# An attention kernel's work reordered at the last block of each head, and its row sums inverted head by head in the long blocks

**Trace summary.** How to read it: one execution, slowest core, us unless ns; L and a number is a source line. 1 busy time by engine, 2 the same in 40 slices (tenths; PEclk the granted TensorE clock), 3 DMA queues, 4 the chain that set the end, 5 groups by cost and what they waited for, 6 DMA issues and landing times.

```text
span 1182.3 us, 18304 instructions
## 1 busy us (share of the span) xinstructions
PE 1094.1 (93%) x5076; PEld 821.7 (70%) x5076; DVE 853.7 (72%) x1628; ACT 584.5 (49%) x1094; POOL 343.6 (29%) x287
## 2 busy tenths in 40 slices
PE   6899989899999898999989999999998788999998
PEld 3688757676787576677766766887676446676686
DVE  6578758774877587757766875777587658888866
ACT  3266636553756465546645554666465422332212
POOL 2544116310431154024214511341130014444421
PEclk8899999999999999999999999999998899999999
DMA  7246656663655565726574755376455662233032
GB/s 244 72 83 148 127 101 106 153 120 71 152 114 118 97 141 112 140 60 147 117 137 78 152 115 104 84 151 123 88 101 98 126 173 58 68 73 83 30 92 79
DMA packets 396487, 131.06 MB, mean 111 GB/s; under 512 B 332924, under 2 KB 385660, under 8 KB 396380
## 3 DMA queue, kind: packets, MB, share of 16 engines
q1 hardware_dynamic: 393692, 124.98, 50.8%
q10 hardware_dynamic: 2688, 4.84, 1.2%
HBM read 52.17 MB, written 2.10 MB: 46 GB/s over the span
## 4 chain that ended last, share of the span: by engine, by line
PE 39%; DVE 28%; issue 12%; ACT 10%; DMA 5%; SPq 3%; POOL 2%; DVEq 1%; ACTq 0%; POOLq 0%
DVE p L1099 7%; PE ps L1315 6%; PE ps L1317 6%; PE ps L1316 6%; DVE rows L1078 5%; ACT p L766 4%; PE ps L1421 3%; PE ps L1422 3%; PE ps L1423 3%; ACT rows L752 3%; DVE znib L1226 3%; DMA pt_odd<-p 3%; PE ps L1434 2%; POOL wo_lo L597 2%; PE ps L1436 2%
## 5 line engine op out<-in xcount | busy, mean ns | idle before, releaser
L1099 DVE SCALAR_TENSOR_TENSOR p<-rows,inv_up,p 128x128 f16<-128x128 f32 (+7 forms) x256 | 245.7, 988 | 86.5 <-ACT p L766 85.3
L752 ACT ACTIVATE rows<-rows,low 128x128 f32<-128x128 f32 (+7 forms) x256 | 197.7, 773 | 206.1 <-DVE low L1078 205.7
L1078 DVE CUSTOM_DVE_ANT_0 rows<-ps,sdist,consts 128x128 f32<-128x128 f32 (+7 forms) x256 | 200.7, 810 | 38.8 <-PE ps L1317 37.2
L586 POOL TENSOR_SCALAR w_hi<-w_raw 128x512 fp32r<-128x512 f32 x72 | 57.3, 796 | 583.4 <-DMA w_raw<-w_qkv_dram 583.4
L766 ACT ACTIVATE p<-rows,inv_up 128x128 f16<-128x128 f32 (+7 forms) x256 | 184.9, 768 | 70.6 <-DVE inv_up L1092 68.0
L1315 PE MATMUL ps<-k_hi,q_hi 128*128 128x512 f32 (+4 forms) x384 | 144.7, 377 | 16.5 <-DVE low L1078 13.6
L1315 PE MATMUL ps<-h_hi,w_hi 128*128 128x512 f32 x320 | 132.4, 414 | 19.4 <-DVE v_bound L1032 8.7
L1316 PE MATMUL ps<-k_lo,q_hi 128*128 128x512 f32 (+4 forms) x384 | 133.4, 347 | 0.0
L1317 PE MATMUL ps<-k_hi,q_lo 128*128 128x512 f32 (+4 forms) x384 | 133.3, 347 | 0.0
L1316 PE MATMUL ps<-h_lo,w_hi 128*128 128x512 f32 x320 | 128.9, 403 | 0.0
L1317 PE MATMUL ps<-h_hi,w_lo 128*128 128x512 f32 x320 | 128.9, 403 | 0.0
(11 more groups left out here) (141 smaller groups left out, 2122.1 us busy)
## 6 DMA issues: line engine op xcount, KB each, us to landing
w_raw<-w_qkv_dram SPq DMA_DIRECT2D x72, 256.0 KB, 3.2
wo_raw<-w_o_dram SPq DMA_DIRECT2D x8, 1024.0 KB, 5.8
wmod<-w_mod_dram ACTq DMA_DIRECT2D x4, 1024.0 KB, 8.1
q<-gate_q_dram SPq DMA_DIRECT2D x40, 64.0 KB, 2.2
q<-up_q_dram SPq DMA_DIRECT2D x40, 64.0 KB, 3.5
qd<-down_q_dram SPq DMA_DIRECT2D x10, 256.0 KB, 3.2
x<-x_dram SPq DMA_DIRECT2D x8, 256.0 KB, 3.9
wv_raw<-w_qkv_dram SPq DMA_DIRECT2D x8, 256.0 KB, 3.4
```

The source lines that it names most:

```text
L752: nc.scalar.activation(e, e, ACT.Exp, scale=-1.0, bias=low[:, i % 2, g:g + 1], accum_out=rowsum[:, i % 2, g:g + 1]).then_inc(exp_done, 1)
L1078: dve.tensor_tensor_reduce(out=halves(row_of(h, w), nb), in0=ps[:, bank:bank + nb, 0:wb], in1=halves(sdist[:, S - w:S], nb), scale=consts[ ...
L1099: dve.scalar_tensor_tensor(out=pair_of(h, w, 2 * w), in0=row_of(h, w), scalar=inv_up[:, i % 2, g:g + 1], in1=pair_of(h, 0, w), op0=ALU.mul ...
```

**Starting point.**

| | before |
|---|---|
| median of 3 runs | 1179.97 us (1179.97 to 1184.84) |
| profiled execution | 1184.11 us, its span 1182.3 us |
| PE busy | 1094.1 us (93%) |
| DVE busy | 853.7 us (72%) |
| ACT busy | 584.5 us (49%) |
| POOL busy | 343.6 us (29%) |
| mean granted clock of TensorE | 0.975 |
| 70 to 960 us of the span: PE / DVE / ACT busy | 835.9 / 632.4 / 497.7 us |
| chain that ended last | PE 39%, DVE 28%, issue 12%, ACT 10%, DMA 5% |

**Reference program.**

```python
h = _layernorm(x) * (1 + ca) + sa                    # x: 1024 tokens x 512
qkv = h @ w_qkv                                      # 32 query heads, 8 key/value heads, D = 128
scores = einsum('bqhgd,bkhd->bhgqk', q, k) * D ** -0.5
bias = where(rel >= 0, -slopes * sqrt(rel), -inf)    # causal
attn = softmax(scores + bias)
x = x + ga * (einsum('bhgqk,bkhd->bqhgd', attn, v).reshape(B, S, NH * D) @ w_o)
h = _layernorm(x) * (1 + cb) + sb
x = x + gb * ffn(h)                                  # GPTQ 4-bit weights, 512 -> 1376 -> 512, silu gate
```

**Modification.** At the last block of a head the four scores of the next head's first block and the second half of its k projection come before the attend of the last block, and DVE and ACT work in that order as well. The first two v projections of a pair move from the start of its unit 0 to the end of the unit before (for the first pair, ahead of the loop). The bound of the next pair's v is computed at unit 12, before that unit's output product, where it was computed after it (TensorE) and in unit 13 (DVE). The load of the next pair's v weights is issued before the transposes of block 7. In blocks with many keys each row sum is inverted alone (before: two heads in one), and ACT writes the high weights of a head right behind its exponential.

```diff
@@ -67,15 +67,16 @@
 
 
 
-GROUPS = [("v", A, 0, 0), ("v", A, 1, 0)]
+GROUPS = []
 for _hd in (A, B):
     for _i in range(NT - 1):
         GROUPS.append(fill_q(_hd, _i))
         if fill_v(_hd, _i):
             GROUPS.append(fill_v(_hd, _i))
     GROUPS += [("k", _hd + 1, 0, 0), fill_q(_hd, NT - 1), ("k", _hd + 1, 0, 1)]
+GROUPS += [("v", N, 0, 0), ("v", N, 1, 0)]
 NF = len(GROUPS)
-EARLY = 7
+EARLY = 9
 EARLY_GROUPS = GROUPS[-EARLY:]
 
 
@@ -123,6 +124,20 @@
     return max(b for b in range(h - 2 * G, h) if set(score_banks(b)) & set(score_banks(h)))
 
 
+def per_inverse(n):
+
+    return 2 if n % NT < NT // 2 else 1
+
+
+INVERSES = sum(G // per_inverse(n) for n in range(UNITS))
+
+
+def inverses(h):
+
+    n, g = h // G % UNITS, h % G
+    return sum(G // per_inverse(b) for b in range(n)) + g // per_inverse(n) + 1 + INVERSES * (h // HEADS)
+
+
 def group_index(kind, hd, n, half):
 
     if (kind, hd, n, half) in GROUPS:
@@ -131,7 +146,7 @@
 
 
 def fill_bank(f):
-    return FILL_BANKS[f % 2] if f >= -3 else f + EARLY + 1
+    return FILL_BANKS[f % 2] if f >= 4 - EARLY else f + EARLY + 1
 
 
 def bound_bank():
@@ -487,6 +502,10 @@
 
             def unit(it, n, final):
                 nxt = n + 1
+                if n == NT - 2 and not final:
+                    sp.wait_ge(proj_done, it * NF + (group_index("v", A, NT - 1, 0) + EARLY + 1))
+                    alone(sp)
+                    load_wv(it + 1)
                 for r in loads_in(n):
                     if not final or r < NU - EARLY_USES:
                         load_use(it, r)
@@ -495,10 +514,6 @@
                         turn(it, nxt, g)
                 if n == 1:
                     load_wo(it, B)
-                if n == NT - 2 and not final:
-                    sp.wait_ge(proj_done, it * NF + (group_index("v", A, NT - 1, 0) + EARLY + 1))
-                    alone(sp)
-                    load_wv(it + 1)
                 if n == NT + 2 and not final:
                     load_wo(it + 1, A)
 
@@ -740,7 +755,7 @@
                 elif kind == "k":
                     ins = nc.scalar.activation(k_hi[:, tok], bank, ACT.Copy)
                 else:
-                    act.wait_ge(scales_ready, it + 1)
+                    act.wait_ge(scales_ready, it + (2 if hd == N else 1))
                     ins = nc.scalar.activation(v16[:, :, 0, n, :],
                                                halves(bank[:, 0:2 * D], 2), ACT.Copy, scale=v_scale[:, 0:1])
                 ins.then_inc(proj_hi, 1)
@@ -756,7 +771,7 @@
 
                 h, i = n * G + g, n % NT
                 w = (i + 1) * P
-                act.wait_ge(inv_ready, it * (HEADS // 2) + (h // 2 + 1))
+                act.wait_ge(inv_ready, it * INVERSES + inverses(h))
 
                 for b in last_users(h):
                     j, total, count = turn_of(b)
@@ -794,29 +809,23 @@
 
             def many_keys(it, n, between):
 
-                exponential(it, n, 0)
-                exponential(it, n, 1)
-                if between:
-                    project_hi(it, *between)
-                weights_hi(it, n, 0)
-                weights_hi(it, n, 1)
-                exponential(it, n, 2)
-                exponential(it, n, 3)
-                weights_hi(it, n, 2)
-                weights_hi(it, n, 3)
+                for g in range(G):
+                    exponential(it, n, g)
+                    weights_hi(it, n, g)
+                    if g == 1 and between:
+                        project_hi(it, *between)
 
             for grp in EARLY_GROUPS[:5]:
                 project_hi(0, grp[0], A, grp[2], grp[3])
             few_keys(0, 0, ("q", A, 0, 1))
             project_hi(0, "k", A, 0, 1)
+            project_hi(0, "v", A, 0, 0)
+            project_hi(0, "v", A, 1, 0)
 
             def unit(it, n, final):
                 hd, i = n // NT, n % NT
                 fill = fill_q(hd, i)
                 fill = None if final and fill[1] == N else fill
-                if n == 0:
-                    project_hi(it, "v", A, 0, 0)
-                    project_hi(it, "v", A, 1, 0)
                 if i > 0:
                     out_hi(it, n - 1)
                 if i < NT - 1:
@@ -828,9 +837,11 @@
                 elif hd == A or not final:
                     project_hi(it, "k", hd + 1, 0, 0)
                     project_hi(it, *fill)
+                    few_keys(it, n + 1, ("k", hd + 1, 0, 1))
                     out_hi(it, n)
-                    few_keys(it, n + 1, None)
-                    project_hi(it, "k", hd + 1, 0, 1)
+                    if hd == B:
+                        project_hi(it, "v", N, 0, 0)
+                        project_hi(it, "v", N, 1, 0)
                 else:
                     out_hi(it, n)
 
@@ -1085,11 +1096,12 @@
             def invert(it, n, g):
 
                 h, i = n * G + g, n % NT
-                dve.wait_ge(exp_done, it * HEADS + (h + 2))
-                dve.reciprocal(inv[:, i % 2, g:g + 2], rowsum[:, i % 2, g:g + 2]).then_inc(inv_raised, 1)
-                dve.wait_ge(inv_raised, it * (HEADS // 2) + (h // 2 + 1))
+                heads = slice(g, g + per_inverse(n))
+                dve.wait_ge(exp_done, it * HEADS + (h + per_inverse(n)))
+                dve.reciprocal(inv[:, i % 2, heads], rowsum[:, i % 2, heads]).then_inc(inv_raised, 1)
+                dve.wait_ge(inv_raised, it * INVERSES + inverses(h))
                 alone(dve)
-                dve.tensor_scalar(inv_up[:, i % 2, g:g + 2], inv[:, i % 2, g:g + 2], P_SCALE, None, ALU.mult
+                dve.tensor_scalar(inv_up[:, i % 2, heads], inv[:, i % 2, heads], P_SCALE, None, ALU.mult
                                   ).then_inc(inv_ready, 1)
 
             def weights_lo(it, n, g):
@@ -1132,16 +1144,18 @@
             def many_keys(it, n, after_two, between):
                 bias_and_minimum(it, n, 0)
                 bias_and_minimum(it, n, 1)
+                invert(it, n, 0)
                 after_two()
-                invert(it, n, 0)
+                weights_lo(it, n, 0)
+                invert(it, n, 1)
+                bias_and_minimum(it, n, 2)
+                bias_and_minimum(it, n, 3)
+                invert(it, n, 2)
+                weights_lo(it, n, 1)
+                weights_lo(it, n, 2)
+                invert(it, n, 3)
                 if between:
                     project_lo(it, *between)
-                weights_lo(it, n, 0)
-                bias_and_minimum(it, n, 2)
-                weights_lo(it, n, 1)
-                bias_and_minimum(it, n, 3)
-                invert(it, n, 2)
-                weights_lo(it, n, 2)
                 weights_lo(it, n, 3)
 
             bound_terms(0)
@@ -1151,23 +1165,22 @@
             scales(0)
             few_keys(0, 0, None, ("q", A, 0, 1))
             project_lo(0, "k", A, 0, 1)
+            project_lo(0, "v", A, 0, 0)
+            project_lo(0, "v", A, 1, 0)
 
             def unit(it, n, final):
                 hd, i = n // NT, n % NT
                 fill = fill_q(hd, i)
                 fill = None if final and fill[1] == N else fill
-                if n == 0:
-                    project_lo(it, "v", A, 0, 0)
-                    project_lo(it, "v", A, 1, 0)
                 if n == 2:
                     next_consts(it, B)
                 if n == NT + 2 and not final:
                     next_consts(it + 1, A)
-                if n == BOUND_UNIT + 1 and not final:
-                    bound(it + 1, bound_bank())
                 if i < NT - 1:
                     (few_keys if i + 1 < NT // 2 else many_keys)(
                         it, n + 1, (lambda: out_lo(it, n - 1)) if i > 0 else None, fill)
+                    if n == BOUND_UNIT and not final:
+                        bound(it + 1, bound_bank())
                     if n > 0:
                         add_product(it, n - 1, final)
                     if fill_v(hd, i):
@@ -1179,15 +1192,12 @@
                     add_product(it, n - 1, final)
                     if hd == A and not final:
                         bound_terms(it + 1)
-
-                    def end_of_head():
-                        out_lo(it, n)
-                        if hd == B:
-                            scales(it + 1)
-
-                    few_keys(it, n + 1, end_of_head, None)
-                    project_lo(it, "k", hd + 1, 0, 1)
+                    few_keys(it, n + 1, None, ("k", hd + 1, 0, 1))
+                    out_lo(it, n)
                     if hd == B:
+                        scales(it + 1)
+                        project_lo(it, "v", N, 0, 0)
+                        project_lo(it, "v", N, 1, 0)
                         add_product(it, n, final)
                 else:
                     out_lo(it, n - 1)
@@ -1367,12 +1377,12 @@
 
             def project(it, kind, hd, n, half):
                 f = group_index(kind, hd, n, half)
-                if f >= -1:
+                if f >= 6 - EARLY:
 
```

(17 more changed lines are left out.)

**Forecast.** TensorE, busy 93% of the span, was taken to bound the attention stage. 1180 - 22.5 (waits removed) - 11 (slow matmuls) + 6 (new wait), inverses neutral, gave about 1153 us, 8 times in 10 between 1136 and 1174 us.

**Outcome.** Run time went down by 2.6%.

The kernel after takes 1150.57 us (median, 1148.37 to 1153.35) against 1180.69 us before, measured beside it: a ratio of 0.9739, 95% interval [0.9703, 0.9775]. The span of the profiled execution fell from 1182.3 to 1151.6 us.

What follows compares the result with a forecast made beforehand.

Steps and rivals of the forecast that it cites:

- The inverses, counted as neutral: Long blocks on DVE: inverses by head add about 20 us, offset by 1.21 us idle before such a pair and earlier-finishing heads.
- The waits at the last attend of a head, 13.8 us: TensorE at a head's last attend: over 4 us of work placed ahead removes all 13.8 us of waits.
- The wait for the bound, 8.7 us: TensorE's wait for the bound, 8.7 us in three times, goes because DVE reduces the bound a block earlier.
- Matmuls at the slow step behind a stall, 11 us: TensorE behind stalls: matmuls take 0.43 us a step instead of 0.23; ten stalls would return 15 us, 11 counted.
- A new wait for wo_lo, 6 us: A pair's first output product comes some 2.8 us sooner, wo_lo's split just in time: up to 8 us added, 6 counted.
- The way to the other side: DVE and ACT pace long blocks, 20 us of inverses land, half the stalls go: about 1187 us; slower by over 0.5%: 0.07.

**Why the total was right and its reasons were not.**

The forecast was 1153 us with 1136 to 1174 us around it, and the kernel took 1150.57 us against 1180.69 us before. Its sum came out nearly right, its account of the cause did not: a gain that it had counted as nothing stood in for gains that it had put elsewhere, and that is luck.

**The main cause.** The row sums of the long blocks inverted head by head set the gain. With that alone, every order left as it was, the kernel took 1146.05 us against 1181.99 us before, 35.9 us faster. With the same instructions but the first inverse held back until the second exponential is done, it took 1175.73 us. So with the old order 29.7 us hang on one thing: the first head's inverse may run beside the second head's exponential, and ACT need not stop between the exponential and the weights. In a block of 1024 keys DVE had waited 1.31 us for the exponential before a joint inverse, ACT 0.66 us for the inverse, and DVE 1.33 us for the weights. The blocks with many keys show where the time went: from the first row minimum to the last low weights the 32 of them lasted 474.1 us on DVE before, 442.5 us with single inverses, 469.8 us with the first inverse held back, and 441.6 us in the changed kernel.

In the changed kernel the way there is a somewhat different one. ACT writes a head's weights right behind its exponential and does stop for each inverse, 135.4 us over the stage against 67.6 us before; it is DVE that waits less, 17.3 us for row sums against 52.4 us and 67.6 us for high weights against 83.8 us. The inverse was not held back in that kernel, so for it the cause rests on the kernels with one part alone: the changes to the long blocks alone gave the whole gain, and all the others without them 17.7 us.

**The inverses, counted as neutral: the step that failed.** The prediction took them as 20 us of added DVE time that idle time, and heads that finish earlier, would make up for. That the added time costs nothing is borne out: the kernel with the inverses held back has 14.3 us more DVE work than before and isn't slower. But the row with 1.21 us of idle time before a joint inverse was read as room for more work, when it was the path itself: DVE waited there for the second of two exponentials while the first sum had long been ready. The Trainium skill, VectorE: DVE Perf Modes, section on the TRN2 errata, says that a VectorE operation on SBUF carries a fixed extra cost per instruction, which one large operation pays once and many small ones each. The trace agrees: a reciprocal of two columns took 0.17 us and one of a single column 0.15 to 0.17 us. Here the price fell where DVE was idle.

**The waits at the last attend of a head, 13.8 us, put down to the order of work there.** They went, and the new order does take them away: in the kernel with every other change and the long blocks as before no such wait is left. But it isn't needed for the gain. With the long blocks changed alone, and the last attend right behind its output product as before, the waits there fell to 1.5 us and the kernel took 1149.45 us, the whole gain; with single inverses alone 5.4 us of them stayed and it took 1146.05 us. The order, the moved v projections, the bound and the earlier v load together gave 17.7 us where the long blocks were left slow (1164.33 us) and 0.4 us, within the spread, where only the inverses had been split (1145.67 against 1146.05 us). Most of what they save is saved already when the long blocks are shorter.

**The wait for the bound, 8.7 us, put down to its place.** It fell to 3.9 us. With only the bound put back in the changed kernel it is 4.9 us and the time 1151.82 us, 1.3 us more with overlapping ranges; with the inverses alone, and the bound never moved, the wait is 3.9 us. So the shorter long blocks take about as much off this wait as was seen, whatever the place of the bound.

**Matmuls at the slow step behind a stall, 11 us.** The size came near: TensorE's busy time in the stage fell by 9.6 us. Its idle time fell by 20.4 us, where 22.5 us less 6 us of new waits were forecast. Behind the wait for the bound the granted clock was 0.53 and the step of the matmuls 0.43 us; then the clock was 1.00 and the step 0.23 us. Two stretches of the kernel before (us, busy times and counts, granted clock, DMA):

```profile
464.30:467.60 3.30, 3.30 (x10) 2.61 (x9) 2.76 (x6) 2.21 (x4) 0.00 (x0) 0.53 1.06 197
467.70:475.00 7.30, 7.30 (x35) 5.50 (x34) 5.87 (x7) 3.69 (x5) 1.93 (x2) 1.00 0.30 67
```

The Trainium skill, TensorE: Matmul & The Clock Gate, section "What's actually happening", says that the granted clock has two levels, 1.2 and 2.4 GHz. The trace agrees with it: the stretch with the 0.43 us step is at the lower one.

**A new wait for wo_lo, 6 us.** It did not come: TensorE waited 0.7 us for wo_lo in the stage before and not measurably after. In its place came 5.0 us in two waits at the start of a pair, and the 6.0 us for w_lo at the start of a head vanished.

**The way to the other side.** It named what holds, that DVE and ACT pace the long blocks, and that each weight pass would wait for its own inverse with no exponential to cover it; it had the added inverses as the cost, and they were the gain. The uncovered waits are real but cost little: ACT's waits for the inverse rose from 67.6 to 135.4 us over the stage, where single inverses in the old order bring them to 41.8 us, and the new orders in the long blocks cost 3.4 us (1149.45 against 1146.05 us, all else being as before).

**What to carry to other kernels.**

When an operation joins two results only to save an instruction, look at what waits for the second of them: here a joint inverse of two row sums kept two engines waiting, and a split that added 128 instructions to DVE made the kernel 3% faster. A wait of the engine with the most work can be a symptom of another engine's lag in the blocks before; moving independent work in front of the wait and curing the lag were substitutes here, so test each alone before adding their gains. Idle time before an instruction is room only if what it waits for isn't itself on the path.

**What the hardware showed beyond that.**

In the changed kernel TensorE stopped in the middle of a score, after eight matmuls of a new pass through the loop, with no semaphore in between and nothing that the profile names as the cause. Its timeline there (start us, us, instruction, idle before):

```profile
501.32 0.28 PE L1326 MATMUL ps<-k_lo,q_hi 128*128 128x256 f32 x1
504.38 0.37 PE L1327 MATMUL ps<-k_hi,q_lo 128*128 128x256 f32 x1 [2.77 <-issue]
...
507.42 0.44 PE L1327 MATMUL ps<-h_hi,w_lo 128*128 128x512 f32 x1
507.70 0.39 PE L1325 MATMUL ps<-h_hi,w_hi 128*128 128x512 f32 x1
```

The stop took 2.8 us, and the matmuls up to 507.7 us ran at the slow step (granted clock 0.53 from 504.3 to 507.7 us, 1.00 behind it). It is in two of three starts of a pair (2.2 and 2.8 us; the attention's fourth pair stands outside the loop), and with 4.2 us in total in the three other kernels where the v projections had left the start of a pair. In the four kernels where they stayed, no such wait inside a score at the start of a pair was over 0.8 us. The first of these stops lasted from 282.8 to 285.0 us. From 283 to 289 us the only DMA packets were two on an instruction queue:

```profile
q14 instruction: 2, 0.02, 1.1%
```

One could take that for the loading of instructions at the loop's jump back. It isn't shown: one of the two packets came only at 285.7 us, when the stop was over, and such packets stand there in a kernel without the long stop as well (four from 283 to 293 us with single inverses alone, where TensorE stopped for 0.8 us). The cause stays open.
